# A recurrence in chunks: its decay products and faded keys computed inside the program before it, in buffers that both programs share

## The chip, the cores and the metric

The kernel runs on one NeuronCore of a Trainium2 chip. The metric is the device time of one execution in microseconds (us), lower is better; the figure given is the median of the runs.

## What is computed

The reference is a small vision tower over 32 images of 37 tokens (36 patches and a class token) with 256 channels: tokens and a norm, an RWKV-6 block, a mixture of 8 experts, a differential attention, a mixture of 32 experts with a shared one. The change touches the RWKV-6 block alone:

```python
xw, xk, xv, xr = (x + xx * (time_maa_f + m_f) for f in "wkvr")   # four mixes of x and the shifted x
r, k, v = xr @ W_r, xk @ W_k, xv @ W_v                            # 16 heads of 16 channels
w = time_decay + tanh(xw @ time_decay_w1) @ time_decay_w2
wd = exp(-exp(w))
# for each token t, with a state S of 16 x 16 for each head:
y_t = r_t . (S + u * k_t v_t^T)
S   = wd_t * S + k_t v_t^T
```

## The kernel before, in words

The program is a row of phases; between two of them semaphores are cleared and all engines meet at a barrier (`phase`, L2088 to L2093). The change is in the first two.

`phase_tokens` (L226 to L501) works on four streams s of eight images, 296 tokens each, channels on partitions in two halves. After tokens and two norms come four mixes f (w, k, v, r). For each pair (f, s), in the order of f and then s:

- TensorE: `mix` (L342, four records in the trace) writes the mix's factor to the stream's PSUM tile;
- VectorE: `apply_mix` (L436, two instructions) makes `mixed`; it reads PSUM and one SBUF tile;
- GpSimd: `xf = mixed + xn` (L501), both read from SBUF;
- TensorE: `project` (L356, eight records), issued three pairs behind the mix (`AHEAD = 3`, L369);
- ScalarE: a copy from PSUM to `c.k`, `c.v` or `c.r` (L485).

The decays come first: their projection is the one of f = 0 (L350), then tanh into `tanh_d` (L472), a second product (L365), and two exponentials of ScalarE into `c.w` (L477, L481), which signal `decay_done`. At the end VectorE multiplies r, u and k (L449, all of it read from SBUF) and TensorE sums over heads (L380). The norms' centred tiles `c.xc` and `tanh_d` are not read any more once the decays are there.

`phase_wkv` (L506 to L801) cuts 36 of the 37 tokens into three chunks of 12 (`LEN`). On VectorE it first makes, by chains of products that go one token further each time, `left` (decay from a token to the end of its chunk, `leave`, L669, 11 products) and `reach` (decay from the start of the chunk, `arrive`, L678, 11 products), with three products `q = r * k` (`multiply`, L696) between them. Then `whole` (L743) and four products that make the faded keys (L746 to L753), then `faded = r * reach` (L756, L758), the first `carry` (L706), and from there a loop over 27 pieces: `multiply` three pieces ahead (`QB = 3`), `times_v` (L716), `carry`, `add_y` (L724).

ScalarE begins with a copy of v into a padded buffer (L778), which shares its memory with the second tile of keys. TensorE's order is written out by hand (L638 to L657): eight transposes of v (`turn`, L584), `head_sums(0)` and `(1)` (L635), sixteen `turn` of the keys with one `head_sums` after each four (numbers 2, 3, 4, 5), then `outer(0)` (L601, 1,024 products of 13 or 25 rows by 32), more `head_sums`, `apply(0)` (L617), `turn_y` (L626) and the same for the second half. Each `turn` of keys waits for `keys_ready`, which the last of the key products signals. `head_sums(n)` needs `q` of n, and from n = 2 on `times_v` of n - 2, since there are two PSUM tiles. ScalarE copies each pair of transposes out of PSUM (L783); `turn(n)` waits for that of two pairs earlier.

Of the kernel before, what the change touches and what calls it, by code (L numbers as in the profile page):

```python
# [17 lines left out]
ALU = mybir.AluOpType  # L18
# [27 lines left out]
PAD_LOW, PICKED = -3.0e38, -3.2e38  # L46

# [160 lines left out]
def setup_stream_buffers(ctx, nc, c, tag, area=None):  # L208


    sb = lambda name, shape, dt=F32: ctx.enter_context(nc.sbuf_tensor(f"{tag}_{name}", shape, dt))
    if area is None:
        c.xc, c.sq, c.xn = ([sb(f"{name}{s}", [P, KH, CH]) for s in range(STREAMS)] for name in ("xc", "sq", "xn"))
# [12 lines left out]
def phase_tokens(nc, c):  # L226
    with ExitStack() as ctx:
        sb = lambda name, shape, dt=F32: ctx.enter_context(nc.sbuf_tensor(name, shape, dt))
        setup_stream_buffers(ctx, nc, c, "tk")
# [12 lines left out]
        tanh_d = [sb(f"tanh_d{s}", [64, CH]) for s in S2]  # L242
# [18 lines left out]
        start_ready, zero_ready = sem("start_ready"), sem("zero_ready")  # L261
        d = c.dram
# [4 lines left out]
        with nc.Block() as block:  # L267
# [34 lines left out]
            def _(pe):  # L302
# [59 lines left out]
                for s in S2:  # L362
                    pe.wait_ge(decay_tanh, n[s])
                    for m in range(KH):
                        last = pe.matmul(c.ps[s][:, m, 0:CH], w_decay2[:, m * P:(m + 1) * P],  # L365
                                         tanh_d[s][:, :], start=True, stop=True)
                    last.then_inc(proj_ready, 1)
# [16 lines left out]
            def _(dve):  # L384
# [46 lines left out]
                def apply_mix(f, s):  # L431
# [3 lines left out]
                    for k in range(KH):  # L435
# [5 lines left out]
                          norm_stages_dve(dve, c, n1, 4, residual_of, mix_input) + [(8, lambda s: apply_mix(0, s))])  # L441
                for f in range(1, 4):
# [17 lines left out]
            def _(act):  # L460
# [9 lines left out]
                for s in S2:  # L470
                    act.wait_ge(decay1_ready, n[s])
                    act.activation(tanh_d[s][:, :], c.ps[s][0:64, 0, 0:CH], ACT.Tanh).then_inc(decay_tanh, 1)  # L472
# [14 lines left out]
            @block.gpsimd  # L487
            def _(pool):
                at = [slice(s * CH, (s + 1) * CH) for s in S2]

                pool.memset(c.raw[0][:, 0:c.zero_tiles * C], 0.0).then_inc(zero_ready, 1)
                for f in range(4):
                    for s in S2:
                        pool.wait_ge(mix_applied, f * STREAMS + s + 1)
                        if f == 0:
                            pool.wait_ge(lora_ready, s + 1)
                        elif f == 1:
                            pool.wait_ge(decay1_ready, s + 1)
# [7 lines left out]
def phase_wkv(nc, c):  # L506
# [3 lines left out]
    LEN, CHUNKS_T = 12, 3  # L510
    ROWS = KH * IMAGES
    HALF = ROWS // 2
    BLK = 32
# [3 lines left out]
    with ExitStack() as ctx:  # L517
# [6 lines left out]
        reach = sb("reach", [P, ROWS, CHUNKS_T, LEN])  # L524
        left = sb("left", [P, ROWS, 2, LEN])
        whole = sb("whole", [P, ROWS, 2])
# [4 lines left out]
        keys = [sb(f"keys{i}", [P, ROWS, BLK]) for i in range(2)]  # L531
        v_pad = keys[1]
# [5 lines left out]
        state = c.raw_all[:, 2 * RAW - 4 * SLOTS * BLK:2 * RAW].rearrange("p (b n) -> p b n", b=4)  # L538
        pa = [ctx.enter_context(nc.psum_tensor(f"wkv_pa{i}", [P, 1024], F32)) for i in range(AB)]
# [3 lines left out]
        padded, left_step, reach_step, keys_step, keys_ready, faded_ready = (  # L543
            sem("padded"), sem("left_step"), sem("reach_step"), sem("keys_step"), sem("keys_ready"), sem("faded_ready"))
# [23 lines left out]
        with nc.Block() as block:  # L568
            @block.tensor
            def _(pe):  # L570
                pe.wait_ge(c.scan_tables_loaded, 16)

                def turn(n):

                    if n < GROUPS:
                        g, source = n, v_pad
                        pe.wait_ge(v_copied, 1)
                    else:
                        g, source = (n - GROUPS) // 2, keys[(n - GROUPS) % 2]
                        pe.wait_ge(keys_ready, 1)  # L580
# [79 lines left out]
            def _(dve):  # L660
                steps = LEN - 1

                def leave(p):

                    if p == LEN - 1:
                        dve.memset(left[:, :, :, p], 1.0).then_inc(left_step, 1)
                        return
                    dve.wait_ge(left_step, LEN - 1 - p)
                    dve.tensor_tensor(left[:, :, :, p], left[:, :, :, p + 1],  # L669
                                      w[:, :, 2 + p:2 + p + LEN + 1:LEN], ALU.mult).then_inc(left_step, 1)  # L670

                def arrive(p):

                    if p == 0:
                        dve.memset(reach[:, :, :, 0], 1.0).then_inc(reach_step, 1)
                        return
                    dve.wait_ge(reach_step, p)
                    dve.tensor_tensor(reach[:, :, :, p], reach[:, :, :, p - 1],  # L678
                                      w[:, :, p:p + 2 * LEN + 1:LEN], ALU.mult).then_inc(reach_step, 1)

# [62 lines left out]
                dve.tensor_tensor(whole[:, :, :], left[:, :, :, 0], w[:, :, 1:LEN + 2:LEN], ALU.mult).then_inc(keys_step, 1)  # L743
                dve.wait_ge(padded, 1)
                dve.wait_ge(turned, GROUPS // 2)
                dve.tensor_tensor(keys[0][:, :, 1:LEN + 1], k[:, :, 1:LEN + 1], left[:, :, 0, :], ALU.mult).then_inc(keys_step, 1)  # L746
                dve.tensor_tensor(keys[1][:, :, LEN + 1:2 * LEN + 1], k[:, :, LEN + 1:2 * LEN + 1], left[:, :, 1, :],
                                  ALU.mult).then_inc(keys_step, 1)
                dve.wait_ge(keys_step, 1)
                dve.tensor_tensor(keys[0][:, :, 0], k[:, :, 0], whole[:, :, 0], ALU.mult).then_inc(keys_step, 1)  # L750
                dve.wait_ge(padded, 2)
                dve.wait_ge(keys_step, 4)
                dve.tensor_tensor(keys[1][:, :, 0:LEN + 1], keys[0][:, :, 0:LEN + 1],  # L753
                                  whole[:, :, 1:2].to_broadcast([P, ROWS, LEN + 1]), ALU.mult).then_inc(keys_ready, 1)
                dve.wait_ge(reach_step, LEN)
# [39 lines left out]
            @block.gpsimd  # L795
            def _(pool):
                pool.memset(faded[:, :, 2 * LEN:44], 0.0).then_inc(cleared, 1)
                pool.memset(faded[:, :, 44 + LEN:FADED_ROW], 0.0).then_inc(cleared, 1)
                pool.memset(keys[0][:, :, LEN + 1:BLK], 0.0).then_inc(padded, 1)
                pool.wait_ge(turned, GROUPS // 2)  # L800
                pool.memset(keys[1][:, :, 2 * LEN + 1:BLK], 0.0).then_inc(padded, 1)  # L801
# [1237 lines left out]
def tower(nc, dram):  # L2039
    with ExitStack() as ctx:  # L2040
# [54 lines left out]
        with ExitStack() as rwkv:  # L2095
            rb = lambda name, shape, dt=F32: rwkv.enter_context(nc.sbuf_tensor(name, shape, dt))
            c.r, c.k, c.w = (rb(name, [P, KH, TOK]) for name in ("r", "k", "w"))
            c.v, c.head_ones, c.side_mask = rb("v", [P, KH, TOK]), rb("head_ones", [P, P]), rb("side_mask", [P, 2])
            phase(phase_tokens)
# [104 lines left out]
```

## Time and profile before

| what | value |
|---|---|
| median of 3 runs | 1097.84 us (1093.99 to 1101.4) |
| the profiled execution, its own time | 1102.55 us |
| its span in the profile | 1100.8 us |
| instructions in the span | 20539 |
| busy over the span | TensorE 956.4 us, VectorE 535.2, ScalarE 288.9, GpSimd 268.3 |

The span is the time from the first to the last instruction that the profiler recorded; the execution's own time is 1.75 us longer. Starts and stretches are counted in us from the start of the span. Busy time of TensorE is that of matmuls, whose ends are modelled; an engine's idle time is put down to what released it. The granted clock is a share of TensorE's full speed: 1.00 is 2.4 GHz and 0.50 is 1.2 GHz.

### The profile page before, as it was taken

To read this page: it belongs to the slowest core of one execution; us is meant where nothing else is said; L and a number is where in the kernel's file an instruction comes from. 1 tells how busy PE (TensorE), PEld (TensorE's weight loads), DVE (VectorE), ACT (ScalarE), POOL (GpSimd) and SP (SyncE) were. 2 spreads that over 40 slices of the span, in tenths; PEclk is the share of its full clock that TensorE was granted. 3 is DMA by queue.
4 is the path that set the end of the run, shared out by engine and by line. 5 is a ranking of instruction groups with operands and counts; after the bars stand their busy time and mean duration, and the time that the engine had idled before them with its cause. 6 is when DMAs were issued, how large, how long until landed. Compare 5 with 4: busy or idle time off the path is not lost. (4 is left out here: it accounts for less than half of the span.)

```text
span 1100.8 us, 20539 instructions
## 1 busy us (share of the span) xinstructions
PE 956.4 (87%) x8471; PEld 845.2 (77%) x8471; DVE 535.2 (49%) x918; ACT 288.9 (26%) x483; POOL 268.3 (24%) x196
## 2 busy tenths in 40 slices
PE   8989757568959999998698795984999999999997
PEld 6756544345849998987595785864999999999997
DVE  1652774556460121110410896135667766676764
ACT  0331211001212211111233683112233323323331
POOL 0024200000023454452000573031224232232420
PEclk9889866666859999999699796785999999999998
DMA  7000000000089899994200001002242331424211
GB/s 279 1 1 0 1 2 3 3 3 26 7 326 322 296 328 309 319 316 114 53 1 0 4 1 58 1 1 97 100 133 85 96 122 73 145 73 116 102 44 45
DMA packets 22919, 110.17 MB, mean 100 GB/s; under 512 B 4646, under 2 KB 12518, under 8 KB 17224
## 3 DMA queue, kind: packets, MB, share of 16 engines
q0 software_dynamic: 8736, 61.35, 16.4%
q1 hardware_dynamic: 14120, 47.91, 12.9%
q8 instruction: 49, 0.80, 0.3%
q14 instruction: 14, 0.11, 0.0%
HBM read 101.71 MB, written 7.53 MB: 99 GB/s over the span
## 5 line engine op out<-in xcount | busy, mean ns | idle before, releaser
L1631 PE MATMUL moe_pu<-hi,moe_whi 128*128 128x392 f32 (+1 forms) x408 | 107.5, 345 | 4.7 <-DVE moe_wlo L1689 4.7
L1631 PE MATMUL moe_pu<-hi,moe_wlo 128*128 128x392 f32 (+1 forms) x408 | 107.4, 345 | 0.0
L1631 PE MATMUL moe_pu<-lo,moe_whi 128*128 128x392 f32 (+1 forms) x408 | 107.1, 344 | 0.0
L1365 PE MATMUL moe_ps<-moe_xt,moe_wt_area 128*128 128x128 f32 x832 | 99.6, 279 | 0.0
L1365 PEld LDWEIGHTS moe_ps<-moe_xt,moe_wt_area 128*128 128x128 f32 x832 | 97.6, 196 | 0.1
L1377 PE MATMUL moe_ps<-moe_wt_area,moe_hid 128*128 128x256 f32 x416 | 93.9, 379 | 0.0
L1454 DVE TENSOR_SCALAR moe_yb<-moe_ps,row_gates 128x256 f32<-128x256 f32 x26 | 12.6, 484 | 161.6 <-PE moe_ps L1377 155.1
L1711 DVE TENSOR_TENSOR moe_hlo<-moe_hid,moe_hhi 128x784 fp32r<-128x784 f32 (+1 forms) x51 | 65.2, 1279 | 47.4 <-ACT moe_hhi L1681 47.4
L1377 PEld LDWEIGHTS moe_ps<-moe_wt_area,moe_hid 128*128 128x128 f32 x416 | 77.1, 190 | 9.4
L1705 DVE TENSOR_TENSOR moe_act_out<-moe_pu,moe_act_out 128x392 f32<-128x392 f32 (+1 forms) x102 | 57.5, 563 | 53.8 <-PE moe_pu L1631 53.3
L1597 POOL CAST moe_whi<-raw 128x1536 fp32r<-128x1536 f32 x16 | 23.5, 1467 | 232.5 <-PE moe_pd L1644 212.4
L1631 PEld LDWEIGHTS moe_pu<-hi,moe_whi 128*128 128x128 f32 x408 | 75.7, 190 | 5.0 <-DVE moe_wlo L1689 5.0
L1681 ACT ACTIVATE moe_hhi<-moe_hid 128x784 fp32r<-128x784 f32 (+1 forms) x51 | 44.0, 863 | 127.2 <-DVE moe_hid L1709 127.2
L1679 ACT ACTIVATE moe_act_out<-moe_pu 128x392 f32<-128x392 f32 (+1 forms) x102 | 50.9, 499 | 99.3 <-PE moe_pu L1631 98.9
L1631 PEld LDWEIGHTS moe_pu<-lo,moe_whi 128*128 128x128 f32 x408 | 75.9, 190 | 0.0
L1631 PEld LDWEIGHTS moe_pu<-hi,moe_wlo 128*128 128x128 f32 x408 | 75.9, 190 | 0.0
L1504 ACT ACTIVATE moe_hid<-moe_ps 128x512 f32<-128x512 f32 x52 | 31.0, 597 | 153.2 <-PE moe_ps L1365 153.2
L1249 POOL DMA_INDIRECT moe_wt_area<-in_blocks,weight_rows x26 | 24.6, 946 | 181.7 <-DVE weight_rows L1106 174.1
L1599 POOL TENSOR_TENSOR moe_wlo<-raw,moe_whi 128x1536 fp32r<-128x1536 f32 x16 | 65.5, 4092 | 1.3
L1709 DVE TENSOR_TENSOR moe_hid<-moe_spread,moe_act_out 128x784 f32<-128x784 f32 (+1 forms) x51 | 61.5, 1205 | 5.3
L1262 POOL DMA_INDIRECT sums<-moe_yb,add_rows x26 | 41.7, 1605 | 84.2 <-DMA sums<-moe_yb,add_rows 66.3
L1644 PE MATMUL moe_pd<-moe_hhi,moe_whi 128*128 128x392 f32 (+1 forms) x204 | 53.4, 343 | 2.6 <-DVE h L1717 2.6
(328 smaller groups left out, 1700.2 us busy)
## 6 DMA issues: line engine op xcount, KB each, us to landing
moe_spread<-gate_rows SPq DMA_DIRECT2D x17, 1184.0 KB, 6.5
raw<-in_moe SPq DMA_DIRECT2D x17, 768.0 KB, 7.7
x_rows<-raw SPq DMA_DIRECT2D x5, 256.0 KB, 2.2
moe_wt_area<-sums SPq DMA_DIRECT2D x5, 256.0 KB, 4.2
raw<-in_wqkv SPq DMA_DIRECT2D x1, 1024.0 KB, 5.3
r<-in_patches SPq DMA_DIRECT2D x2, 432.0 KB, 4.3
k<-in_patches SPq DMA_DIRECT2D x1, 864.0 KB, 5.6
w<-in_patches SPq DMA_DIRECT2D x1, 864.0 KB, 7.3
```

The costliest lines, as they stand in the source:

```text
L1262: pool.indirect_dma_start(c.sums[:, :], bass.IndirectOffsetOnAxis(ap=c.add_rows[:, b:b + 1], axis=0), yb[b % YB][:, :], None, compute_op=A ...
L1365: last = pe.matmul(pu[b % 2][j // 4][:, j % 4, :], up_at(wt[b % WB], k, j), xt[b % 2][:, k, :], start=(k == 0), stop=(k == KH - 1))
L1377: last = pe.matmul(pd[b % 2][:, 0:C], hid[b % 2][:, j, :], down_at(wt[b % WB], j), start=(j == 0), stop=(j == UP - 1))
L1504: act.activation(hid[b % 2][:, 4 * q:4 * q + 4, :], pu[b % 2][q][:, :, :], ACT.Silu).then_inc(hid_ready, 1)
L1599: pool.tensor_tensor(wlo[b][:, :], raw[b][:, 0:WIDTH], whi[b][:, :].bitcast(F32), ALU.subtract).then_inc(split_done, 1)
L1631: last = pe.matmul(pu[j][:, 0:w], up_at(wt[b], k, j), xt[:, k, at], start=(n == 0), stop=(n == 5))
L1644: last = pe.matmul(pd[:, m, 0:w], down_at(wt[b], j, m), xt[q][:, j, 0:w], start=(n == 0), stop=(n == 3 * DOWN - 1))
L1679: act.activation(o[:, j, 0:w], pu[bank][:, 0:w], ACT.Silu).then_inc(act_done, 1)
L1681: act.activation(hhi[q][:, :, 0:w], hid[q][:, :, 0:w], ACT.Copy).then_inc(hi_ready, 1)
L1705: dve.tensor_tensor(act_out[q][:, a, 0:w], pu[2 * a + 1][:, 0:w], act_out[q][:, a, 0:w], ALU.mult).then_inc(multiplied, 1)
L1709: dve.tensor_tensor(hid[q][:, :, 0:w], spread[b][:, :, at], act_out[q][:, :, 0:w], ALU.mult).then_inc(weighted, 1)
L1711: dve.tensor_tensor(hlo[q][:, :, 0:w], hid[q][:, :, 0:w], hhi[q][:, :, 0:w].bitcast(F32), ALU.subtract).then_inc(hid_split, 1)
```

## The change

`left`, `reach`, `whole` and the two tiles of keys become buffers that live through both phases. The keys' memory (4,096 floats a partition) is used in `phase_tokens` by `c.xc` and `tanh_d`, which lie in its first 3,552. The 22 products of `leave` and `arrive` and the five that make `whole` and the keys are issued by VectorE in `phase_tokens`, behind `apply_mix` of single pairs: two steps of each chain (four instructions) after the pairs (1, 2), (1, 3), (2, 0), (2, 1), (2, 2), the last step after (2, 3), and the keys in three parts after (3, 0), (3, 1), (3, 2). Before the first of them VectorE waits for all of `decay_done`, before the keys for the copies of k. GpSimd clears the unused columns of the keys after its addition of (1, 3). In `phase_wkv` VectorE begins with `multiply(0)`, `multiply(1)`, the two `faded` products, `multiply(2)` and `carry`; the transposes of keys wait for nothing of VectorE; v is padded into the memory that later holds the state. TensorE's and ScalarE's orders stay.

```diff
+            c.reach, c.left = rb("reach", [P, ROWS, CHUNKS_T, LEN]), rb("left", [P, ROWS, 2, LEN])
+            c.whole = rb("whole", [P, ROWS, 2])
+            c.key_area = rb("key_area", [P, 2 * ROWS * BLK])
...
-        tanh_d = [sb(f"tanh_d{s}", [64, CH]) for s in S2]
+        tanh_d = [c.key_area[0:64, STREAMS * KH * CH + s * CH:STREAMS * KH * CH + (s + 1) * CH] for s in S2]
...
+                def fades(first, end):
+                    for p in range(first, end):
+                        leave(LEN - 1 - p)
+                        arrive(p)
+                def place_keys(step):
+                    if step == 0:
+                        dve.wait_ge(evacuated, 2 * STREAMS)
+                        dve.wait_ge(left_step, LEN)
...
                 for f in range(1, 4):
                     for s in S2:
                         apply_mix(f, s)
+                        if f == 1 and s == 2:
+                            dve.wait_ge(decay_done, STREAMS)
+                        if f == 1 and s >= 2:
+                            fades(1 + 2 * (s - 2), 3 + 2 * (s - 2))
+                        elif f == 2:
+                            fades(5 + 2 * s, min(7 + 2 * s, LEN))
+                        elif f == 3 and s < 3:
+                            place_keys(s)
+                dve.wait_ge(reach_step, LEN)
+                dve.wait_ge(keys_done, 1)
+                dve.wait_ge(padded, 1)
...
                         pool.tensor_tensor(xf[s][:, :, :], mixed[s][:, :, :], xn[s][:, :, :], ALU.add).then_inc(xf_ready, 1)
+                        if (f, s) == (1, STREAMS - 1):
+                            pool.wait_ge(decay_done, STREAMS)
+                            pool.memset(keys[0][:, :, LEN + 1:BLK], 0.0)
+                            pool.memset(keys[1][:, :, 2 * LEN + 1:BLK], 0.0).then_inc(padded, 1)
...
-        v_pad = keys[1]
+        v_pad = c.raw_all[:, 2 * RAW - ROWS * BLK:2 * RAW].rearrange("p (r x) -> p r x", x=BLK)
...
-                        pe.wait_ge(keys_ready, 1)
...
-                for p in range(LEN):
-                    leave(LEN - 1 - p)
-                    arrive(p)
-                    if p in (2, 5, 8):
-                        multiply(p // 3)
-                dve.wait_ge(left_step, LEN)
...
+                multiply(0)
+                multiply(1)
                 dve.tensor_tensor(faded[:, :, 0:2 * LEN], r[:, :, 1:1 + 2 * LEN],
...
+                multiply(2)
```

## Rows read from the trace of the kernel before

**Rows 1.** Busy time of each engine in two stretches, then granted clock and DMA

```profile
79.00:127.00 48.00, 46.28 (x158) 29.54 (x156) 19.24 (x36) 10.46 (x17) 17.38 (x12) 0.93 0.00 0
127.00:140.00 13.00, 5.91 (x20) 4.21 (x20) 12.46 (x32) 4.61 (x9) 3.16 (x4) 0.67 0.00 1
```

**Rows 2.** Waits in the recurrence: total us, times, longest

```profile
PE wkv_pq L601 <- issue: 15.2, 7, 2.5
...
PE wkv_pa L635 <- DVE wkv_z L716: 11.6, 8, 3.7
...
PE wkv_pq L584 <- DVE wkv_keys L753: 5.1, 1, 5.1
```

**Rows 3.** Timeline of the recurrence: start, duration, engine; in brackets idle before, releaser

```profile
127.12 1.98 ACT L778 ACTIVATE wkv_keys<-v 128x2048 f32<-128x2048 f32 x1 [5.13 <-PEq L2092]
...
129.25 3.87 PE L584 MATMUL wkv_pq<-ident_p,wkv_keys 128*128 128x128 f32 x16 [3.97 <-ACT wkv_keys L778]
...
132.91 2.24 PE L635 MATMUL wkv_pa<-wkv_q,head_ones 128*128 128x352 f32 x4
...
140.27 1.97 PE L584 MATMUL wkv_pq<-ident_p,wkv_keys 128*128 128x128 f32 x8 [5.11 <-DVE wkv_keys L753]
...
145.90 1.51 PE L635 MATMUL wkv_pa<-wkv_q,head_ones 128*128 128x352 f32 x2 [3.66 <-DVE wkv_z L716]
...
148.91 1.38 PE L635 MATMUL wkv_pa<-wkv_q,head_ones 128*128 128x352 f32 x2
...
151.79 0.76 PE L635 MATMUL wkv_pa<-wkv_q,head_ones 128*128 128x352 f32 x2
...
153.25 0.76 PE L635 MATMUL wkv_pa<-wkv_q,head_ones 128*128 128x352 f32 x2
...
154.28 1.55 PE L601 MATMUL wkv_pq<-wkv_v_t,wkv_keys_t 13*32 13x32 f32 x161 [0.27 <-ACT wkv_keys_t L783]
...
170.22 1.06 DVE L696 TENSOR_TENSOR wkv_q<-wkv_carried,k 128x864 f32<-128x864 f32 x1 [11.29 <-PE wkv_pa L635]
```

**Rows 4.** Groups by line and form: busy us, mean ns, idle before

```profile
L678 DVE TENSOR_TENSOR wkv_reach<-wkv_reach,w 128x192 f32<-128x192 f32 x11 | 5.6, 510 | 0.0
...
L669 DVE TENSOR_TENSOR wkv_left<-wkv_left,w 128x128 f32<-128x128 f32 x11 | 4.5, 413 | 0.0
...
L696 DVE TENSOR_TENSOR wkv_q<-r,k 128x352 f32<-128x352 f32 x6 | 3.1, 524 | 0.4 <-PE wkv_pa L635 0.4
...
L799 POOL MEMSET wkv_keys<- 128x1216 f32 x1 | 1.1, 1113 | 0.0
L753 DVE TENSOR_TENSOR wkv_keys<-wkv_keys,wkv_whole 128x832 f32<-128x832 f32 x1 | 1.0, 1026 | 0.1
```

**Rows 5.** Timeline of the projections

```profile
82.50 4.32 PE L356 MATMUL tk_ps<-xf,w_rkv 128*128 128x296 f32 x8
...
88.00 2.26 PE L356 MATMUL tk_ps<-xf,w_rkv 128*128 128x296 f32 x8
...
91.49 0.96 DVE L436 SCALAR_TENSOR_TENSOR mixed<-tk_ps,vec,xx 128x296 f32<-128x296 f32 x2 [2.42 <-PE tk_ps L342]
...
92.53 1.43 POOL L501 TENSOR_TENSOR xf<-mixed,tk_xn 128x592 f32<-128x592 f32 x1 [1.95 <-DVE mixed L436]
...
98.14 2.26 PE L356 MATMUL tk_ps<-xf,w_rkv 128*128 128x296 f32 x8
```

**Rows 6.** Timeline where the last addition of GpSimd meets products of VectorE

```profile
116.03 3.01 DVE L449 SCALAR_TENSOR_TENSOR mixed<-r,vec,k 128x296 f32<-128x296 f32 x4
116.19 1.65 POOL L501 TENSOR_TENSOR xf<-mixed,tk_xn 128x592 f32<-128x592 f32 x1 [1.95 <-DVE mixed L436]
```

**Rows 7.** Line L449: durations in ns, min/median/max, then first and last start

```profile
L449 DVE SCALAR_TENSOR_TENSOR mixed<-r,vec,k x8: 513/522/1699, 116.0 to 122.5; 128x296 f32<-128x296 f32 x8
```

**Rows 8.** Two stretches of one us: columns as in rows 1, granted clock third from last

```profile
134.00:135.00 1.00, 1.00 (x3) 0.34 (x1) 1.00 (x4) 0.00 (x0) 0.00 (x0) 0.65 0.00 0
...
80.00:81.00 1.00, 1.00 (x4) 0.68 (x3) 0.77 (x2) 1.00 (x3) 0.51 (x1) 0.55 0.00 0
```

More of the change, by code:

```diff
@@ L46 @@
 PAD_LOW, PICKED = -3.0e38, -3.2e38
+LEN, CHUNKS_T, BLK = 12, 3, 32
+ROWS = KH * IMAGES
 BT = 128
@@ L205, in norm_stages_dve, with setup_stream_buffers @@
             (lag + 2, scale)]
-def setup_stream_buffers(ctx, nc, c, tag, area=None):
+def setup_stream_buffers(ctx, nc, c, tag, area=None, centred=None):
     sb = lambda name, shape, dt=F32: ctx.enter_context(nc.sbuf_tensor(f"{tag}_{name}", shape, dt))
     if area is None:
-        c.xc, c.sq, c.xn = ([sb(f"{name}{s}", [P, KH, CH]) for s in range(STREAMS)] for name in ("xc", "sq", "xn"))
+        c.sq, c.xn = ([sb(f"{name}{s}", [P, KH, CH]) for s in range(STREAMS)] for name in ("sq", "xn"))
+        if centred is None:
+            centred = sb("xc", [P, STREAMS * KH * CH])
+        c.xc = [centred[:, s * KH * CH:(s + 1) * KH * CH].rearrange("p (k n) -> p k n", k=KH) for s in range(STREAMS)]
     else:
@@ L228, in phase_tokens @@
         sb = lambda name, shape, dt=F32: ctx.enter_context(nc.sbuf_tensor(name, shape, dt))
-        setup_stream_buffers(ctx, nc, c, "tk")
+        setup_stream_buffers(ctx, nc, c, "tk", centred=c.key_area)
         S2 = range(STREAMS)
@@ L261, in phase_tokens @@
         start_ready, zero_ready = sem("start_ready"), sem("zero_ready")
+        padded, left_step, reach_step, keys_step, keys_done = (
+            sem("padded"), sem("left_step"), sem("reach_step"), sem("keys_step"), sem("keys_done"))
+        by_row = lambda t: t[:, :, :].rearrange("p k (b t) -> p (k b) t", t=SEQ)
+        k_rows, w_rows = by_row(c.k), by_row(c.w)
+        left, reach, whole, keys = c.left, c.reach, c.whole, c.keys
         d = c.dram
@@ L365, in _ @@
                         last = pe.matmul(c.ps[s][:, m, 0:CH], w_decay2[:, m * P:(m + 1) * P],
-                                         tanh_d[s][:, :], start=True, stop=True)
+                                         tanh_d[s], start=True, stop=True)
                     last.then_inc(proj_ready, 1)
@@ L441, in _, with leave, arrive @@
                           norm_stages_dve(dve, c, n1, 4, residual_of, mix_input) + [(8, lambda s: apply_mix(0, s))])
+                def leave(p):
+                    dve.wait_ge(left_step, LEN - 1 - p)
+                    dve.tensor_tensor(left[:, :, :, p], left[:, :, :, p + 1],
+                                      w_rows[:, :, 2 + p:2 + p + LEN + 1:LEN], ALU.mult).then_inc(left_step, 1)
+                def arrive(p):
+                    dve.wait_ge(reach_step, p)
+                    dve.tensor_tensor(reach[:, :, :, p], reach[:, :, :, p - 1],
+                                      w_rows[:, :, p:p + 2 * LEN + 1:LEN], ALU.mult).then_inc(reach_step, 1)
+                def fades(first, end):
[6 more added lines that the diff above has]
+                        dve.wait_ge(left_step, LEN)
+                        dve.tensor_tensor(whole[:, :, :], left[:, :, :, 0], w_rows[:, :, 1:LEN + 2:LEN], ALU.mult).then_inc(keys_step, 1)
+                        dve.tensor_tensor(keys[0][:, :, 1:LEN + 1], k_rows[:, :, 1:LEN + 1], left[:, :, 0, :], ALU.mult).then_inc(keys_step, 1)
+                    elif step == 1:
+                        dve.tensor_tensor(keys[1][:, :, LEN + 1:2 * LEN + 1], k_rows[:, :, LEN + 1:2 * LEN + 1], left[:, :, 1, :],
+                                          ALU.mult).then_inc(keys_step, 1)
+                        dve.wait_ge(keys_step, 1)
+                        dve.tensor_tensor(keys[0][:, :, 0], k_rows[:, :, 0], whole[:, :, 0], ALU.mult).then_inc(keys_step, 1)
+                    else:
+                        dve.wait_ge(keys_step, 4)
+                        dve.tensor_tensor(keys[1][:, :, 0:LEN + 1], keys[0][:, :, 0:LEN + 1],
+                                          whole[:, :, 1:2].to_broadcast([P, ROWS, LEN + 1]), ALU.mult).then_inc(keys_done, 1)
+                dve.memset(left[:, :, :, LEN - 1], 1.0).then_inc(left_step, 1)
+                dve.memset(reach[:, :, :, 0], 1.0).then_inc(reach_step, 1)
                 for f in range(1, 4):
@@ L471, in _ @@
                     act.wait_ge(decay1_ready, n[s])
-                    act.activation(tanh_d[s][:, :], c.ps[s][0:64, 0, 0:CH], ACT.Tanh).then_inc(decay_tanh, 1)
+                    act.activation(tanh_d[s], c.ps[s][0:64, 0, 0:CH], ACT.Tanh).then_inc(decay_tanh, 1)
                 for s in S2:
@@ L501, in _ @@
                         pool.tensor_tensor(xf[s][:, :, :], mixed[s][:, :, :], xn[s][:, :, :], ALU.add).then_inc(xf_ready, 1)
+                        if (f, s) == (1, STREAMS - 1):
+                            pool.wait_ge(decay_done, STREAMS)
+                            pool.memset(keys[0][:, :, LEN + 1:BLK], 0.0)
+                            pool.memset(keys[1][:, :, 2 * LEN + 1:BLK], 0.0).then_inc(padded, 1)
 def phase_wkv(nc, c):
-    LEN, CHUNKS_T = 12, 3
-    ROWS = KH * IMAGES
     HALF = ROWS // 2
-    BLK = 32
     GROUPS = HALF // 4
@@ L523, in phase_wkv @@
         carried = sb("carried", [P, ROWS, CHUNKS_T, LEN])
-        reach = sb("reach", [P, ROWS, CHUNKS_T, LEN])
-        left = sb("left", [P, ROWS, 2, LEN])
-        whole = sb("whole", [P, ROWS, 2])
+        reach = c.reach
         FADED_AT, FADED_ROW = (0, LEN, 44), 64
@@ L530, in phase_wkv @@
         y_tok = sb("y_tok", [P, GROUPS, P])
-        keys = [sb(f"keys{i}", [P, ROWS, BLK]) for i in range(2)]
-        v_pad = keys[1]
+        keys = c.keys
         keys_t = [sb(f"keys_t{i}", [P, GROUPS, C]) for i in range(2)]
@@ L542, in phase_wkv @@
         cleared, y_taken, y_turned = sem("cleared"), sem("y_taken"), sem("y_turned")
-        padded, left_step, reach_step, keys_step, keys_ready, faded_ready = (
-            sem("padded"), sem("left_step"), sem("reach_step"), sem("keys_step"), sem("keys_ready"), sem("faded_ready"))
+        faded_ready = sem("faded_ready")
         q_ready, summed, z_ready, y_added, r_carried = sem("q_ready"), sem("summed"), sem("z_ready"), sem("y_added"), sem("r_carried")
@@ L660, in _ @@
             def _(dve):
[L661 to L679, printed above, removed]
                 def multiply(n):
@@ L735, in add_state @@
                     dve.wait_ge(state_added, 2 * (half + 1))
-                for p in range(LEN):
-                    leave(LEN - 1 - p)
-                    arrive(p)
-                    if p in (2, 5, 8):
-                        multiply(p // 3)
-                dve.wait_ge(left_step, LEN)
[L743 to L755, printed above, removed]
+                multiply(0)
+                multiply(1)
                 dve.tensor_tensor(faded[:, :, 0:2 * LEN], r[:, :, 1:1 + 2 * LEN],
@@ L798, in _ @@
                 pool.memset(faded[:, :, 44 + LEN:FADED_ROW], 0.0).then_inc(cleared, 1)
-                pool.memset(keys[0][:, :, LEN + 1:BLK], 0.0).then_inc(padded, 1)
-                pool.wait_ge(turned, GROUPS // 2)
-                pool.memset(keys[1][:, :, 2 * LEN + 1:BLK], 0.0).then_inc(padded, 1)
 def gate_weights_dve(dve, act_sems, c, r, experts, top, logits):
@@ L2098, in tower @@
             c.v, c.head_ones, c.side_mask = rb("v", [P, KH, TOK]), rb("head_ones", [P, P]), rb("side_mask", [P, 2])
+            c.reach, c.left = rb("reach", [P, ROWS, CHUNKS_T, LEN]), rb("left", [P, ROWS, 2, LEN])
+            c.whole = rb("whole", [P, ROWS, 2])
+            c.key_area = rb("key_area", [P, 2 * ROWS * BLK])
+            c.keys = [c.key_area[:, i * ROWS * BLK:(i + 1) * ROWS * BLK].rearrange("p (r x) -> p r x", x=BLK) for i in range(2)]
             phase(phase_tokens)
```

## The prediction

> **What bounds the kernel now.** I read the table of stretches first. From 79 to 127 us, the projections, TensorE is busy 46.28 of 48 us and VectorE 19.24 [rows 1]; at the start of the recurrence, 127 to 140 us, it is the other way round: VectorE 12.46 of 13 us, TensorE 5.91 [rows 1]. So work of VectorE is moved from where it bounds to where it has room. The list of waits then says what this work holds up: TensorE waits 5.1 us once for the last key product before it may transpose keys, and in all 11.6 us, 3.7 at most, for `times_v` before `head_sums` [rows 2].
>
> The timeline gives the order [rows 3]. The reader is to follow TensorE: transposes of v from 129.25, `head_sums(0)` and `(1)` from 132.91 to 135.15, nothing for 5.11 us, transposes of keys at 140.27, nothing for 3.66 us (VectorE still has `faded` and `carry` ahead of the first `times_v`), `head_sums(2)` at 145.90, `outer(0)` at 154.28. And one row of VectorE: after its queue has run dry it sits 11.29 us idle until 170.22, for a `head_sums` that stands behind `outer(0)`. So from `outer(0)` on TensorE's order decides, and the gain of the change is by how much `outer(0)` starts earlier. It isn't the sum of what VectorE is rid of.
>
> **What leaves the recurrence.** 11 products of L678 (5.6 us), 11 of L669 (4.5 us), `whole` and the four key products, of which the longest is L753 with 1.03 us [rows 4]. From the stretch: 12.46 us busy less three `q` products of 0.524 us [rows 4] is 10.9 us, and the part of L753 past 140 us comes to it: some 11 us. Left on VectorE ahead of the first `times_v` are those three products, `faded` and `carry`. In the trace `faded`, `carry`, `multiply(3)` and `times_v(0)` lie between the last key product (140.27, when TensorE's wait for it ends) and 145.90, when TensorE's wait for `times_v(0)` ends [rows 3]: 5.6 us, so 4.6 us for the first two. Started with the phase, 127.12 to 127.3, with three `q` products of 0.5 us, they end near 133.4. `head_sums(0)` ends about 134.1 (half of 132.91 to 135.15). VectorE is therefore no longer late: `times_v(0)` runs at about 135, and TensorE needs it at 136 or later.
>
> **The new start of the recurrence.** What is late next is the copy of v, 127.12 to 129.10, and the transposes behind it; neither is changed, so 129.25 and 132.91 stand, and 135.15 as the end of `head_sums(1)`. Then, without the wait:
> - the first four `turn` of keys at 135.2: 1.97 us at the low clock [rows 3], half of it at the full one. I take 1.0 to 1.97, so `head_sums(2)` starts at 136.2 to 137.1;
> - from `head_sums(2)` to `(5)`, three rounds of one `head_sums` and four `turn`. A round took 3.01 us at the low clock (145.90 to 148.91) and 1.46 at the full one (151.79 to 153.25) [rows 3]: 4.4 us or 9.0 us;
> - from `head_sums(5)` to `outer(0)`, 1.03 us at the full clock (153.25 to 154.28), twice that at the low one.
>
> Which clock? The row of 134 to 135 us has 0.65 [rows 8]: the granted clock, at its lower level of 1.2 GHz since TensorE's pause at the barrier, rose to 2.4 GHz in the middle of it, 5.4 us after the transposes of v began. In the kernel before that was wasted on the wait for keys; the later rounds began at 0.50 again, which their 1.38 us against 0.76 us for the same `head_sums` show [rows 3]. Without the pause TensorE works on, so I take the full clock: `outer(0)` starts at 136.2 + 4.4 + 1.0 = 141.6 up to 142.5, say 142.1, which is 12.2 us before 154.28. At the low clock all along: 137.1 + 9.0 + 2.1 = 148.2, a gain of 6.1 us. The upper end is 154.28 - 141.6 = 12.7 us. I take 12.2 as the rows of the full clock are the nearest.
>
> Does VectorE hold up a round? `times_v(3)` has `multiply(6)` (about 1.15 us) ahead of it and both wait for `head_sums(3)`, near 138.2; it ends near 139.8, `head_sums(5)` wants it at 140.6. The margin is 0.8 us, the tightest of this part. After `outer(0)` everything moves along: VectorE's 11.29 us of idle time [rows 3] cover a shift of TensorE of 12.2 us because VectorE's queue itself moves forward by 10 us or more.
>
> **What comes to the projections.** A slot (one mix, one projection) is 3.38 us: VectorE works 0.96 and waits 2.42 [rows 5]. Four chain products cost 2 x 0.51 + 2 x 0.41 = 1.85 us by their own durations [rows 4]. Neighbours overlap: 32 instructions, longer ones among them, took 12.46 us [rows 1], 0.39 us each, so four cost 1.56 us at most. The key products after (3, 0) to (3, 2) are 1.0 to 1.4 us in each. All of it is under 2.42 us: cost 0 if VectorE were alone. The clearing by GpSimd is 1.11 us [rows 4] and 0.4 for the smaller one, behind its addition of (1, 3), before the mix of (2, 0) reaches it: 0 to 0.3 us late. What lay in the keys' memory, `c.xc` and `tanh_d`, is not read any more by then: no wait. The waits for `decay_done` and for the copies of k are over when VectorE comes to them.
>
> But VectorE is not alone. Where products of VectorE with both operands in SBUF met GpSimd's addition, four of them took 3.01 us [rows 6], and one of the eight took 1.699 us against a median of 0.522 [rows 7]; the addition took 1.65 us in place of 1.43 [rows 5, 6]. One product was thus held up for nearly the whole addition, and the addition for part of a product. Every group of added products falls beside such an addition. If the first gets in ahead and the others wait, a slot of VectorE is 0.96 + 0.39 + 1.43 + 3 x 0.39 = 3.9 us, 0.5 us over 3.38. This happens in the slots (1, 3) to (2, 2) and adds up to some 2 us by (2, 3), and to no more later, as (2, 3) has two products and the key steps are shorter. Before (1, 3) the mix comes late anyhow. Cover: the addition of (2, 0) ends at 92.53 + 1.43 = 93.96 and its projection starts at 98.14 [rows 5], so 4.2 us of slack, since `project` runs three slots behind. So TensorE isn't held up; near the end of the phase the slack is smaller, and I put 0.2 us there (0 to 1).
>
> The Trainium skill, page "SBUF — State Buffer", section "Who interferes with whom", says that a VectorE instruction with two SBUF inputs and a GpSimd instruction that reads SBUF exclude each other for their whole length, and that the order of issue decides who waits. The two rows agree with an exclusion and not with sharing. By that rule VectorE's slot is 3.9 us, without it 0.96 + 1.56 = 2.5 us; the sum is the same as long as the slack of 4.2 us lasts.
>
> **Sum.** 12.2 - 0.2 = 12.0 us. The profiled execution of 1102.55 us would be 1090.55. It was 4.7 us over the median, so against the median of the runs, 1097.84 us: 1085.8 us. That is 1.09% faster; about 1%, or 11 us, is what a measurement of this kernel can tell from no change.
>
> **Rivals.**
> 1. The clock does not stay up. Rounds at 3.01 us: gain 6.1 us, 1091.9 us. For it: at 80 to 81 us the clock fell to the low level although TensorE was busy throughout [rows 8]. Against: the same mixture of transposes and `head_sums` got the full clock at 151.79. 12%.
> 2. Code or the pieces after it take the gain back: `outer(0)` is held up by "issue" seven times in both halves, 2.5 us at most [rows 2], its first 161 records running unbroken [rows 3]. If, being reached 12 us earlier, it has less of its instructions at hand, that is one or two more stops, up to 5 us, and a low clock in `apply` some 2 more: gain 5 us, 1092.8 us. Against: between the transposes of v, which end near 133.1, and `outer(0)` there are still 9 us with few instructions in them. 10%.
> 3. Slower: the exclusion eats the slack. If VectorE, GpSimd and TensorE wait in a ring, TensorE gets pauses in the projections and its clock falls. At the low level a slot is 88.00 - 82.50 = 5.5 us [rows 5], 2.1 more than 3.38; eight such slots cost 17 us, so 5 us slower than before: 1102.8 us. It turns from a gain to a loss from six such slots. It needs a lateness of over 4.2 us where I find 2. 5%.
> 4. The gain isn't there since something else ends last, `times_v` in every round for one: gain 2 to 4 us, 1095 us. 5%.
>
> **How the numbers follow.** Forecast 68%, 1085.8 us; the cases above 12, 10, 5 and 5%. Of the forecast's 68%, gains run from 9.5 to 13 us, to which the scatter of a median comes (the three runs spread over 7.4 us, so some 2.5 us); that is over 1% (11 us) in about three cases of four: faster 0.52. Within 1%: the rest and rivals 1, 2, 4: 0.43. Slower by over 1% needs rival 3, or a good part of it: 0.05. The range holds the forecast with scatter below, to 1081.5, and takes in rivals 1 and 2 above, to 1093.
>
> **What would show it.** In the profile after: transposes of keys start within 1 us of the end of `head_sums(1)`, near 135; `head_sums(2)` near 136.5; `outer(0)` between 141 and 143, and the granted clock at 1.00 from 135 to then. The barrier between the two phases stays within 1 us of 126. VectorE's idle time before the `multiply` that follows `outer(0)` is 7 to 11 us. Single chain products show durations of 1 to 1.8 us, GpSimd's additions 1.4 to 1.8, and TensorE shows no wait for `xf` beyond the one of 0.8 us that it has. I am wrong if TensorE waits for `xf` or VectorE there, if the clock is 0.50 between 135 and 142, or if `outer(0)` takes much more than its 12.3 us.

## The result, and the profile after

| | median | runs | ratio to the kernel before, 95% interval |
|---|---|---|---|
| before | 1099.5 us | 4 | |
| after | 1085.23 us (1082.52 to 1088.12) | 4 | 0.9879 [0.983, 0.9927] |
| after, measured again | 1087.25 us (1079.9 to 1091.66) | 9 | 0.9897 [0.9865, 0.9929] |

The change makes the kernel about 1.1% faster: 1.2% in the first measurement, 1.0% in the second, where 1.09% was forecast. The second ratio is to a median of 1098.25 us, measured beside it. So the gain is 14.3 us in one measurement and 11.0 us in the other, for a forecast of 12.0; that the median after, 1085.23 us, lies so close to the 1085.8 us forecast is in part luck. The two profiles differ by more, 1100.8 us of span before and 1080.7 after. 13.4 us of it lie ahead of the expert blocks; of the rest, 6.1 us lie between them and the attention's projections and are not the change's (experiment 1), 0.6 us behind.

First the stretches, as in [rows 1]. VectorE's work has moved from the second to the first, and TensorE, which was busy 5.91 us of the 13, is busy 10.47:

```profile
79.00:127.00 48.00, 46.55 (x159) 29.78 (x157) 37.58 (x63) 10.75 (x18) 23.11 (x14) 0.93 0.00 0
127.00:140.00 13.00, 10.47 (x53) 8.19 (x54) 11.26 (x17) 8.09 (x21) 1.63 (x2) 0.74 0.00 1
```

The 37.58 us of VectorE in the projections (19.24 before) are not work: products that stand still count as busy. The waits of TensorE in the recurrence, as in [rows 2]: the one of 5.1 us for the keys is gone, that for `times_v` is 8.0 us in place of 11.6, and the copy of v, 4.0 us, is what is left at the start:

```profile
PE wkv_pq L656 <- issue: 12.2, 6, 2.3
PE wkv_pa L690 <- DVE wkv_z L751: 8.0, 7, 2.1
...
PE wkv_pq L639 <- ACT raw L797: 4.0, 1, 4.0
```

The timeline of the recurrence, as in [rows 3] (L639 are the transposes, L690 `head_sums`, L656 `outer`):

```profile
127.41 1.97 ACT L797 ACTIVATE raw<-v 128x2048 f32<-128x2048 f32 x1 [5.15 <-PEq L2108]
...
129.53 3.87 PE L639 MATMUL wkv_pq<-ident_p,raw 128*128 128x128 f32 x16 [3.98 <-ACT raw L797]
...
133.19 2.29 PE L690 MATMUL wkv_pa<-wkv_q,head_ones 128*128 128x352 f32 x4
...
135.31 1.04 PE L639 MATMUL wkv_pq<-ident_p,key_area 128*128 128x128 f32 x8
...
136.19 0.76 PE L690 MATMUL wkv_pa<-wkv_q,head_ones 128*128 128x352 f32 x2
...
137.71 0.76 PE L690 MATMUL wkv_pa<-wkv_q,head_ones 128*128 128x352 f32 x2
...
139.18 0.76 PE L690 MATMUL wkv_pa<-wkv_q,head_ones 128*128 128x352 f32 x2
...
139.58 0.52 DVE L751 TENSOR_TENSOR wkv_z<-wkv_pa,v 128x352 f32<-128x352 f32 x1
...
140.70 0.76 PE L690 MATMUL wkv_pa<-wkv_q,head_ones 128*128 128x352 f32 x2
...
141.67 1.62 PE L656 MATMUL wkv_pq<-wkv_v_t,wkv_keys_t 13*32 13x32 f32 x169 [0.21 <-ACT wkv_keys_t L802]
...
157.17 1.06 DVE L731 TENSOR_TENSOR wkv_q<-wkv_carried,k 128x864 f32<-128x864 f32 x1 [10.06 <-PE wkv_pa L690]
```

The reader is to see that TensorE has no pause between 129.53 and 141.67 but one of 0.21 us at its end, and that every `head_sums` from 136.19 on takes 0.76 us, the duration of the full clock, where the first two of [rows 3] took 1.51 and 1.38. The granted clock of two single us, third from last as in [rows 8], has the rise:

```profile
134.00:135.00 1.00, 1.00 (x3) 0.50 (x3) 0.39 (x1) 0.09 (x1) 0.00 (x0) 0.50 0.00 0
135.00:136.00 1.00, 1.00 (x9) 0.84 (x8) 1.00 (x4) 0.05 (x1) 0.00 (x0) 0.96 0.00 0
```

Counted from the start of the copy of v, `outer(0)` comes at 14.26 us in place of 27.16. In the projections the timeline shows how the products share with GpSimd's addition (L559), two slots of it:

```profile
95.14 0.96 DVE L446 SCALAR_TENSOR_TENSOR mixed<-tk_ps,vec,xx 128x296 f32<-128x296 f32 x2 [0.81 <-PE tk_ps L352]
96.02 0.39 DVE L455 TENSOR_TENSOR left<-left,w 128x128 f32<-128x128 f32 x1
96.18 1.53 POOL L559 TENSOR_TENSOR xf<-mixed,tk_xn 128x592 f32<-128x592 f32 x1 [0.55 <-DVE mixed L446]
96.33 1.74 DVE L461 TENSOR_TENSOR reach<-reach,w 128x192 f32<-128x192 f32 x1
...
98.70 0.95 DVE L446 SCALAR_TENSOR_TENSOR mixed<-tk_ps,vec,xx 128x296 f32<-128x296 f32 x2
99.57 0.39 DVE L455 TENSOR_TENSOR left<-left,w 128x128 f32<-128x128 f32 x1
99.73 2.65 POOL L559 TENSOR_TENSOR xf<-mixed,tk_xn 128x592 f32<-128x592 f32 x1 [2.02 <-DVE mixed L446]
99.88 0.49 DVE L461 TENSOR_TENSOR reach<-reach,w 128x192 f32<-128x192 f32 x1
```

In the first slot the addition goes through behind the first product and the next product takes 1.74 us; in the second all four products go through and the addition takes 2.65 us.

### The profile page after: what moved, and what is told of

It reads as the page before. It is cut to its first block and busy times, and to the rows that moved or that the text cites. A ratio compares the mean times of both kernels' runs of the same rounds, so it can differ in the third digit from the quotient of the medians.

```text
span 1080.7 us, 20524 instructions
## 1 busy us (share of the span) xinstructions
PE 949.0 (88%) x8471; PEld 841.4 (78%) x8471; DVE 542.5 (50%) x918; ACT 288.8 (27%) x483; POOL 272.3 (25%) x196
```

## The experiments

Each profile starts its recurrence at another time, since the granted clock in the phases before falls at other moments (the sums over heads of the last projections start at 120.8 to 126.8 us). So places are counted from a mark: from the copy of v (`outer(0)` at 27.16 before, 14.26 after), or, where that copy is moved, from the start of the sums over heads (33.15 before, 20.27 after; the experts' phase at 135.04 and 121.39).

**1. What is repeated: `after_again`, `before_again`.** No edit.

> The changed kernel once more, unaltered, to tell what of its profile is repeated. My theory: the start of the recurrence is the same within 0.3 us (outer(0) at 141.4 to 142.0 us, first matmul of the experts' phase near 242.8), so the change is worth 13.4 us there; what the first pair of profiles shows beyond it, 6.1 us between the start of the expert blocks (305.7 against 319.1) and the attention's projections (530.6 against 550.1), is scatter of the experts' weight transfers and will come out differently here. Rival: the 6 us belong to the change and this profile shows 224.9 us between those two points again, not 225 to 231. Time against the kernel before: ratio 0.985 to 0.991.

> The kernel before once more, unaltered. My theory: outer(0) at 154.3 and the experts' phase at 256.2 within 0.5 us, while the stretch from the first expert block to the attention's projections, 231.0 us in the first profile, differs by some us. Rival: it is 231.0 within 0.5 us again.

Measured: the changed kernel has `outer(0)` at 14.18 and the experts' phase at 121.09, the kernel before at 25.68 and 132.08. `before_again`, `keys_back` and `double_fades` were executed once each, so they have a profile and no ratio. The stretch from the first expert block to the attention's projections, the profile of the kernel before, then of the same kernel again (the changed kernel's two profiles have 224.9 and 231.2 us):

```profile
319.10:550.10 231.00, 213.55 (x1468) 195.09 (x1468) 42.31 (x91) 42.77 (x68) 92.45 (x79) 0.94 0.78 263
```

```profile
316.70:542.20 225.50, 210.26 (x1468) 193.45 (x1468) 41.72 (x91) 42.72 (x68) 91.53 (x79) 0.95 0.80 269
```

Same work, 5.5 us apart, with a DMA share of 0.78 and 0.80 and 263 and 269 GB/s in the last two columns. Both kernels show either value: the 6.1 us are scatter. That the weight transfers are its source was argued, not tested. My theory for the kernel before was too tight: `outer(0)` came 1.5 us earlier from the copy of v, since the clock rose after one slow round and not after two (148 to 150 us at 0.68), and the experts' phase another 1.5 us earlier:

```profile
149.39 0.76 PE L635 MATMUL wkv_pa<-wkv_q,head_ones 128*128 128x352 f32 x2
...
153.35 1.55 PE L601 MATMUL wkv_pq<-wkv_v_t,wkv_keys_t 13*32 13x32 f32 x161 [0.16 <-ACT wkv_keys_t L783]
```

So the kernel before has no fixed `outer(0)`. Over the two profiles of each, the change brings it forward by 11.4 to 13.0 us, and the experts' phase by 10.7 to 14.0 us.

**2. The clock's part: `before_warm`.** On the kernel before:

```diff
+                flat = c.r[:, :, :].rearrange("p k n -> p (k n)")
+                def keep_busy(times):
+                    for i in range(times):
+                        pe.matmul(pq[:, 3, :], c.head_ones[:, :], flat[:, 0:512], start=True, stop=True)
                 head_sums(0)
                 head_sums(1)
                 done = 2
+                keep_busy(6)
                 for n in range(GROUPS, 3 * GROUPS):
                     turn(n)
+                    if n == GROUPS + 3:
+                        keep_busy(5)
```

> On the kernel before: eleven products of 512 columns that nobody reads are put into TensorE's two pauses (six after head_sums(1), five before head_sums(2)), results into a bank that outer(0) writes over. My theory gives the clock 2.9 us of the 12.9 us: with TensorE kept busy the granted clock stays 1.00 from 134.7, head_sums(2) still starts at 145.9 since VectorE sets it, but the rounds take 1.46 us in place of 3.0 and outer(0) starts at 151.4 in place of 154.28. Rival: the clock isn't what makes the rounds slow (ScalarE's copies or VectorE are), and outer(0) stays at 154.3 or comes later by what the added products overrun.

Measured: `head_sums(2)` at 18.78 from the mark, exactly as before (18.78), and `outer(0)` at 24.40, 2.8 us earlier than in `before` and 1.3 us earlier than in `before_again`; ratio 0.9963 [0.9935, 0.9991]. TensorE's rows, with VectorE's order untouched:

```profile
146.82 4.46 PE L643 MATMUL wkv_pq<-r,head_ones 128*128 128x512 f32 x10
...
151.53 0.83 PE L635 MATMUL wkv_pa<-wkv_q,head_ones 128*128 128x352 f32 x2 [0.25 <-DVE wkv_z L723]
...
153.07 0.76 PE L635 MATMUL wkv_pa<-wkv_q,head_ones 128*128 128x352 f32 x2
```

The `head_sums` from number 2 on take 0.83 or 0.76 us, where the first two took 1.51 and 1.38. A kernel with 11 products more is faster, by 0.4% in this one measurement, whose interval ends near 1. The pause costs twice: its own length, and the one or two rounds behind it at 3.0 us in place of 1.5. Of the 12.9 us up to `outer(0)` between the first two profiles, 10.0 lie ahead of `head_sums(2)` (8.78 in place of 18.78): 8.8 are the two pauses, and 0.9 of the rest the first eight transposes of keys, 1.04 us in place of 1.97. 2.9 us lie in the rounds, by the clock; against `before_again` it is 1.4 us there.

**3. The order alone: `reorder_only`.** On the kernel before, nothing leaves the phase:

```diff
+                multiply(0)
+                multiply(1)
                 for p in range(LEN):
                     leave(LEN - 1 - p)
-                    arrive(p)
-                    if p in (2, 5, 8):
-                        multiply(p // 3)
...
+                multiply(2)
...
+                    if n == 6:
+                        for p in range(LEN):
+                            arrive(p)
...
```

The keys follow the chain `left`; `multiply(2)` and `carry` follow the keys; `faded` follows `reach`.

> The kernel before with nothing moved out of the recurrence, only the order of VectorE changed: multiply(0) and (1), the chain left, the keys, multiply(2), carry; the chain reach and the faded products are made where VectorE idles during outer(0). My theory (what counts is what lies ahead of the keys and of the first times_v): keys done near 136.2, first times_v near 139.7, head_sums(2) near 139.8, outer(0) near 145.3, so 9 us of the 12.9 us without touching the projections; ratio 0.991 to 0.993. Rival (the gain is VectorE's work taken out of the phase): VectorE's work in the phase is the same, so outer(0) moves by less than 3 us and the time stays within 0.3%.

Measured: 0.9943 [0.9917, 0.9969], 1092.42 us. `head_sums(2)` at 13.13 (12.7 expected), `outer(0)` at 21.11: 6.1 us earlier than in `before` (4.6 than in `before_again`), where I expected 9 and the rival under 3. The rival is refuted. What I missed:

```profile
141.08 1.10 PE L584 MATMUL wkv_pq<-ident_p,wkv_keys 128*128 128x128 f32 x8 [1.40 <-DVE wkv_keys L752]
...
144.61 1.51 PE L635 MATMUL wkv_pa<-wkv_q,head_ones 128*128 128x352 f32 x2 [2.44 <-DVE wkv_z L716]
...
147.62 1.38 PE L635 MATMUL wkv_pa<-wkv_q,head_ones 128*128 128x352 f32 x2
```

A pause of 2.44 us is left, the clock is at 0.50 behind it, and one round takes 3.0 us. I had reckoned with fast rounds.

**4. The keys alone back: `keys_back`.** On the changed kernel, `whole` and the four key products stand behind `multiply(1)` again, and `turn` waits for them.

> On the changed kernel: whole and the four key products go back into the recurrence, behind multiply(1); both chains stay in the projections. My theory: keys are ready near 131.8, before TensorE can take them (134.95), so there is no wait for them; but the first times_v moves behind them to about 137.8, head_sums(2) to 137.9 (136.19 in the changed kernel), outer(0) to 143.0 to 143.4 (141.67). Rival (work moved is time gained): outer(0) 3.5 us later, at 145.2.

```profile
138.13 0.83 PE L689 MATMUL wkv_pa<-wkv_q,head_ones 128*128 128x352 f32 x2 [1.33 <-DVE wkv_z L750]
```

`head_sums(2)` at 10.39 from the mark (8.78 after) and `outer(0)` at 16.01, 1.75 us later, for some 3.3 us of work (by starts); expected 1.3 to 1.7. The wait is for `times_v`, none is for the keys. So the two things that the change moves from ahead of TensorE have different margins: the keys are ready some 3.8 us early even here, and the first `times_v` has 1.7 us in the changed kernel (3.3 less the 1.6 by which `head_sums(2)` moved).

**5. A chain that needn't be moved: `reach_late`.** On the changed kernel, `fades` issues `leave` only, and the loop over the pieces gets:

```diff
+                    if n == 6:
+                        dve.memset(reach[:, :, :, 0], 1.0).then_inc(reach_step, 1)
+                        for p in range(1, LEN):
+                            arrive(p)
...
```

The two `faded` products, which read `reach`, move there too.

> On the changed kernel: the chain reach (11 products and a memset) is taken out of the projections and, with the faded products, put where VectorE idles during outer(0), 10.06 us of idle time. My theory: no cost, outer(0) at 141.7 or up to 0.5 us earlier, the head_sums behind it unmoved, idle time of VectorE there down to 1 to 4 us, experts' phase at 242.4 to 243.0. Rival: VectorE ends later than TensorE there and the phase gets 1 to 3 us longer.

Measured: `outer(0)` at 13.95, the experts' phase at 120.69 from the sums over heads, VectorE's idle time behind it 1.75 us, as expected; 1084.66 us, 0.9825 [0.9762, 0.9888]. The chain `reach`, half of what was moved, brings nothing by being moved to the projections.

**6. The cover in the projections: `double_fades`.** On the changed kernel each pair of `leave` and `arrive` is followed by the same two products once more, written to memory that is free (`c.lo`, `c.hi`).

> On the changed kernel: each of the 22 chain products of the projections is issued a second time with its result into memory that is free then, so four pairs of products a slot more. My theory (exclusion with GpSimd's addition, 4.2 us of cover): VectorE's slot becomes 0.96 + 8 x 0.36 + 1.43 = 5.2 us at most in place of 3.38, 1.8 us late a slot, the cover is eaten after two or three slots and the phase of projections gets 2 to 5 us longer, with waits of TensorE for GpSimd's xf. Rival (no exclusion, only shared time): a slot is 0.96 + 2.9 = 3.8 us, 2.5 us late after six slots, still under the cover, and the phase ends at 126.4 as in the changed kernel.

```profile
102.25 5.65 POOL L564 TENSOR_TENSOR xf<-mixed,tk_xn 128x592 f32<-128x592 f32 x2 [3.44 <-DVE mixed L447]
...
105.80 0.80 DVE L456 TENSOR_TENSOR left<-left,w 128x128 f32<-128x128 f32 x1
106.38 3.70 PE L367 MATMUL tk_ps<-xf,w_rkv 128*128 128x296 f32 x8 [1.72 <-POOL xf L564]
```

TensorE waits 1.72 us for `xf`, and the projection behind it takes 3.70 us in place of 2.26, as the clock has fallen (0.76 in 106 to 108 us, 0.50 in 108 to 110). The sums over heads start at 124.25 us against 120.76 in `after_again`, whose earlier phases are alike: 3.5 us (2 to 5 expected), for twice the products. That is rival 3 of the prediction in small: it comes with twice the products and not with the change's own. The start of the recurrence is untouched by it (`outer(0)` at 14.19 from the copy of v).

**7. A further version: `v_early`, `v_early_again`, `v_only`, `v_and_reach`.** The changed kernel's chain starts with ScalarE's copy of v. Here ScalarE makes it in the projections, the transposes of v wait for nothing, and the `faded` products go to VectorE's idle time:

```diff
                         act.activation(dst[:, :, at[s]], c.ps[s][:, :, 0:CH], ACT.Copy).then_inc(evacuated, 1)
+                    if f == 2:
+                        act.wait_ge(evacuated, 3 * STREAMS)
+                        act.activation(c.v_pad[:, :, :], by_row(c.v)[:, :, 0:BLK], ACT.Copy)
...
-                        pe.wait_ge(v_copied, 1)
...
+                    if n == 6:
+                        dve.tensor_tensor(faded[:, :, 0:2 * LEN], r[:, :, 1:1 + 2 * LEN],
```

`v_only` leaves the faded products ahead of `carry`; `v_and_reach` adds the edit of 5.

> On the changed kernel: ScalarE copies v into its padded buffer in the phase of projections (it waits 2.7 us in each slot there), TensorE's transposes of v wait for nothing, and the two faded products are made where VectorE idles during outer(0). My theory is that after the change the copy of v, 127.41 to 129.38, is what starts TensorE's chain: transposes of v start near 127.5 in place of 129.53, outer(0) near 139.7 in place of 141.67, time 1.5 to 2.1 us lower than the changed kernel's (ratio to the kernel before 0.986). Rival: VectorE is the bound again (its three q products and the carry must end before 132.5); then outer(0) comes at 141 or later and the gain is under 0.7 us.

> The version with the early copy of v once more, unaltered, since its median lay 11.8 us under the changed kernel's where the trace shows 2.8 us up to outer(0) and 4.4 us up to the experts' phase. My theory: the rest was scatter, and this time the ratio to the kernel before is 0.984 to 0.988. Rival: the early copy is worth 8 us or more, ratio under 0.981.

> The early copy of v alone, the faded products back ahead of the carry. My theory: VectorE now has three q products, faded and carry (6.1 us) between the phase's start and the first times_v, and head_sums(0) ends about 4.3 us after the start, so times_v(0) ends 7.2 us after it, while TensorE could begin head_sums(2) at 5.9 us: the q and z products become late by about 1 us and outer(0) starts 1.0 to 1.5 us later than with the faded products in the idle time (16.4 to 16.9 us after the last projection sums end or 18.4 to 18.9 us after they start, in place of 17.42). Rival: the order of the faded products doesn't matter (17.4 to 17.6 us).

> Early copy of v, and both the chain reach and the faded products in VectorE's idle time during outer(0); the projections keep only the chain left and the keys. My theory: outer(0) 17.4 us after the start of the last projection sums as with the early copy alone, the experts' phase 116.5 to 117.5 us after them, time equal to the early copy's within its interval. Rival: with the early copy VectorE has less idle time in outer(0) than the 8.5 us that chain and faded take, and the pieces behind come 1 us or more later.

| from the start of the sums over heads | `outer(0)` | experts' phase | median | ratio [interval] |
|---|---|---|---|---|
| after, after_again | 20.27, 20.20 | 121.39, 121.09 | 1085.23, 1087.25 | 0.9879, 0.9897 |
| v_only | 18.68 | 119.11 | 1082.57 | 0.9871 [0.9834, 0.9907] |
| v_early | 17.42 | 116.83 | 1075.41 | 0.9797 [0.9759, 0.9835] |
| v_early_again | 16.14 | 114.31 | 1079.5 | 0.9837 [0.9807, 0.9868] |
| v_and_reach | 16.15 | 115.88 | 1080.55 | 0.9844 [0.9811, 0.9877] |

`v_early` moves `outer(0)` by 2.8 us (2.0 expected), `v_only` by 1.6 only: with the copy out of the way VectorE is late by the faded products, as expected. In `v_early_again` it is 4.1 us, and the first rows of its recurrence say why:

```profile
127.66 1.06 PE L641 MATMUL wkv_pq<-ident_p,raw 128*128 128x128 f32 x8 [1.89 <-PEq L2110]
...
129.04 1.21 PE L641 MATMUL wkv_pq<-ident_p,raw 128*128 128x128 f32 x8 [0.31 <-ACT wkv_v_t L804]
...
130.08 1.35 PE L692 MATMUL wkv_pa<-wkv_q,head_ones 128*128 128x352 f32 x4
```

The clock stayed up: the transposes of v take 1.06 and 1.21 us in place of 3.87 for both. TensorE's pause at the barrier is 1.89 us here and 3.98 in the changed kernel, but that its length decides is not shown: in `v_early`, with the same 1.89 us, the second half fell to the low level (1.97 us), and in `before_warm`, with 3.96 us, the first half was at the full one (1.06 us). The ratios of this version are 0.4 to 1.0% lower than the changed kernel's, whichever measurements are paired. The traces show 4.3 to 7.1 us up to the experts' phase; the first median lay 11.8 us under that of `after_again`, which is more, and the repeat, with a smaller gain, agrees with scatter as the reason. `v_and_reach` has the clock of `v_early_again` and its `outer(0)`, but its experts' phase comes 1.6 us later. That is the size of its rival, yet VectorE still idles 2.42 us behind `outer(0)`, and `before` and `before_again` differ by 1.5 us in the same stretch: it stays open. By time `v_early` has the lowest medians here; the interval of `v_early_again` overlaps those of `v_only` and `v_and_reach`, so it is not shown to be faster than they are.

## Why the prediction was right, and where it was not

- That TensorE's order from `outer(0)` on decides, and VectorE's idle time of 11.29 us covers the shift: right. The idle time is 10.06 us (7 to 11 forecast), and `outer(0)` is followed by 101.1 us up to the experts' phase in place of 101.9, which is no gain that can be told apart (100.4 in `before_again`).
- The sum: `head_sums(2)` forecast at 136.2 to 137.1, at 136.19; `outer(0)` at 141.6 to 142.5, at 141.67; the shift from the mark 12.9 us for a term of 12.2. The full clock was assumed from one row; the changed kernel's rows from 136.19 on and experiment 2 show it. Some luck is in the size: the term was taken from a profile with two slow rounds, and against `before_again`, with one, the same change is worth 11.4 us.
- The margin of VectorE in the last round was put at 0.8 us; `times_v(3)` ends at 140.10 and `head_sums(5)` starts at 140.70: 0.6 us.
- The step that failed is the lateness in the projections, "0.5 us over 3.38" a slot, adding up "to some 2 us". It did not add up. The mixes of (2, 0) and (2, 2) are the latest, some 0.2 us, and those of (2, 1) and (2, 3) wait for TensorE again. The assumption was that the addition always gets in behind the first product. In the slots (1, 3), (2, 1) and (2, 3) it does so, and there VectorE had waited before the mix; in (2, 0) and (2, 2), where it comes without a pause, all four products go ahead and the addition waits 1.2 us (2.65 us in place of 1.43, where 1.4 to 1.8 was forecast). Lateness of VectorE thus turns into lateness of GpSimd, for which the cover of 4.2 us is there.
- The 0.2 us put into the sum for the projections did not come. From the projection at 88.00 us before and 88.27 after to the sums over heads TensorE takes 33.13 us in both; the 0.27 us were there already, and the same stretch has 33.13 and 33.12 us in the repeated profiles. First the line of the kernel before, then two of the changed one:

```profile
121.13 4.15 PE L380 MATMUL tk_ps<-mixed,head_ones 128*128 128x296 f32 x16
```

```profile
88.27 2.26 PE L366 MATMUL tk_ps<-xf,w_rkv 128*128 128x296 f32 x8
...
121.40 4.15 PE L390 MATMUL tk_ps<-mixed,head_ones 128*128 128x296 f32 x16
```

- Rival 1 (the clock does not stay up) did not come in the changed kernel's two profiles. In the kernel with the order alone the clock was low again, but behind a pause of 2.44 us, which the changed kernel does not have. Rival 2: the stops by "issue" in `outer` are 12.2 us in place of 15.2, so no more of them. Rival 3 appears with twice the products, at 3.5 us. Rival 4 did not come: no `head_sums` ahead of `outer(0)` waits for `times_v`, and the 8.0 us of such waits that are left lie behind it and were there before (11.6 us less the 3.66 of [rows 3]).
- The Trainium skill, page "SBUF — State Buffer", section "Who interferes with whom", says that the two engines exclude each other for whole instructions and that the order of issue decides who waits. The 1.74 us products and 2.65 us additions agree with the exclusion. With the order they agree only if the recorded starts are not the moments of issue: by its recorded start the addition of 99.73 came before the product of 99.88 and still waited for it and the two behind it, while that of 96.18, as far ahead of its product (96.33), went first. The measurement decides here; what sets the order stays open.

## What to carry to other kernels

Work on a late engine is worth moving by what it holds up, and not by its length: some 11 us of products brought 11.4 to 13.0 us since the pauses that they made also cost the clock, while half of them, the chain that nothing ahead of `outer(0)` waited for, brought nothing. Look first whether the order alone does it (4.6 to 6.1 us here), then for what becomes the start of the chain; the next step, a copy moved out of the same place together with the `faded` products, brought another 0.4 to 1.0%. Two profiles of one kernel can differ by as much as the change in stretches that it doesn't touch: compare places counted from a mark.

## What was not expected of the hardware

- Eleven products without a reader made a kernel 0.4% faster in the one measurement of it (0.9963 [0.9935, 0.9991]).
- GpSimd's addition and VectorE's products do not always take the same turns: in the slots with four chain products, in both profiles of the changed kernel, the addition is held up (2.65 us) where VectorE comes to the mix without a pause, and one product (1.74 us) where it comes with one. That is no rule yet: in `double_fades`, where an addition is still running when the products come, a product waits after a mix without a pause (1.75 us at 97.42). There eight products in a row hold an addition for 2.7 us (4.10 us in place of 1.43).
- After a barrier with TensorE idle for 1.9 us, the granted clock stayed 1.00 in one profile and fell within 2 us of the restart in another of the same kernel.
